# A fused state-space and channel mixer in fp32 split products: V's products moved ahead of most of R's, with the engine orders laid out around it

## The diff under test

TensorE: in the loop V's blocks 0 to 2 stand before R's block 0, V's block 3 after it, and R's blocks 1 to 3 close the step; tile 0 and the last tile are changed alike, and the last product of the kernel is now R's block 3. `v_product` waits for each chunk of K's activation as it comes and for each attention block's sum, where it waited for all four. The gate waits for its own sigmoid only. The orders of SyncE, ScalarE, VectorE and GpSimd are changed around this, and so is the order of the weight loads and splits at the start. No arithmetic instruction is added or removed. The reordered lists of the start, and those of the stretch into the last tile on ScalarE and VectorE, are left out here; they move the same calls by a few places.

```diff
@@ -270,9 +270,9 @@
 
             def last():
                 store(NT - 1, 1, NT // 2 - 1)
+                store(NT, 0, NT // 2)
                 store_block(0)
                 store_block(1)
-                store(NT, 0, NT // 2)
                 store_block(2)
                 store_block(3)
 
@@ -394,10 +394,9 @@
                 if tb == 0:
                     if isinstance(u, int) and u == 0:
                         pe.wait_ge(s_wlo[8], CH)
-                    pe.wait_ge(ka_split, 4 * u + 4)
-                    if after_att:
-                        pe.wait_ge(summed, 4 * u + 8)
-                if not after_att:
+                if after_att:
+                    pe.wait_ge(summed, 4 * u + 5 + tb)
+                else:
                     pe.wait_ge(w_done, 4 * u - 3 + tb)
                 if isinstance(u, int) and u == NT - 1 and tb == TB - 1:
                     pe.wait_ge(w_done, 4 * u + 1)
@@ -405,8 +404,12 @@
                         three(half_bank[:, k], [(cols(ka_hi, f, tb), cols(ka_lo, f, tb), wv_hi[:, f, k], wv_lo[:, f, k])
                                                   for f in range(CH)]).then_inc(v_ready, 1)
                     return
-                three(av_bank[tb][:, :], [(cols(ka_hi, f, tb), cols(ka_lo, f, tb), wv_hi[:, f, :], wv_lo[:, f, :])
-                                          for f in range(CH)]).then_inc(v_ready, 1)
+                for f in range(CH):
+                    if tb == 0:
+                        pe.wait_ge(ka_split, 4 * u + f + 1)
+                    mm = three(av_bank[tb][:, :], [(cols(ka_hi, f, tb), cols(ka_lo, f, tb), wv_hi[:, f, :], wv_lo[:, f, :])],
+                               first=f == 0, last=f == CH - 1)
+                mm.then_inc(v_ready, 1)
 
             def first():
                 keep_clock(0)
...
                 att_h(1, 3)
+                v_product(0, 0)
+                v_product(0, 1)
+                v_product(0, 2)
                 r_product(0, 0)
                 r_product(0, 1)
                 r_product(0, 2)
-                v_product(0, 0)
+                v_product(0, 3)
                 r_product(0, 3)
-                v_product(0, 1)
-                v_product(0, 2)
-                v_product(0, 3)
 
             def step(t, par, j):
                 u = t - 1
                 proj_z(t)
+                proj_b(t)
                 att_x(t, 0)
-                proj_b(t)
                 att_x(t, 1)
                 att_x(t, 2)
+                att_x(t, 3)
                 k_product(u, 0)
                 k_product(u, 1)
                 k_product(u, 2)
                 att_h(t, 0)
                 att_h(t, 1)
                 k_product(u, 3)
-                att_x(t, 3)
                 att_h(t, 2)
                 att_h(t, 3)
+                v_product(u, 0)
+                v_product(u, 1)
+                v_product(u, 2)
                 r_product(u, 0)
+                v_product(u, 3)
                 r_product(u, 1)
                 r_product(u, 2)
                 r_product(u, 3)
-                v_product(u, 0)
-                v_product(u, 1)
-                v_product(u, 2)
-                v_product(u, 3)
 
             def last():
                 u = NT - 1
                 proj_z(NT - 1)
                 att_x(NT - 1, 0)
+                proj_b(NT - 1)
                 att_x(NT - 1, 1)
-                proj_b(NT - 1)
+                att_x(NT - 1, 2)
                 k_product(NT - 2, 0)
                 k_product(NT - 2, 1)
                 k_product(NT - 2, 2)
-                k_product(NT - 2, 3)
                 att_h(NT - 1, 0)
                 att_h(NT - 1, 1)
-                att_x(NT - 1, 2)
+                k_product(NT - 2, 3)
+                att_x(NT - 1, 3)
                 att_h(NT - 1, 2)
-                att_x(NT - 1, 3)
                 r_product(NT - 2, 0)
                 att_h(NT - 1, 3)
                 r_product(NT - 2, 1)
                 r_product(NT - 2, 2)
+                v_product(NT - 2, 0)
+                r_product(NT - 2, 3)
                 t2(NT - 1, 0)
-                r_product(NT - 2, 3)
                 t2(NT - 1, 1)
-                v_product(NT - 2, 0)
+                v_product(NT - 2, 1)
                 t2(NT - 1, 2)
                 t2(NT - 1, 3)
-                v_product(NT - 2, 1)
                 v_product(NT - 2, 2)
                 v_product(NT - 2, 3)
                 k_product(u, 0)
@@ -518,12 +521,12 @@
                 k_product(u, 3)
                 r_product(u, 0, xT_hi, xT_lo)
                 r_product(u, 1, xT_hi, xT_lo)
-                r_product(u, 2, xT_hi, xT_lo)
-                r_product(u, 3, xT_hi, xT_lo)
                 v_product(u, 0, after_att=False)
                 v_product(u, 1, after_att=False)
+                r_product(u, 2, xT_hi, xT_lo)
                 v_product(u, 2, after_att=False)
                 v_product(u, 3, after_att=False)
+                r_product(u, 3, xT_hi, xT_lo)
 
             run(pe, first, step, last)
 
...
@@ -737,52 +740,52 @@
                 load_exp_log()
                 softplus_exp_log(t)
                 u4_block(t - 2, 2)
+                u4_block(t - 2, 3)
                 scale_prev(u, 0, 0)
                 scale_prev(u, 0, 1)
                 scale_prev(u, 0, 2)
                 mix_round(u, 0, 0)
+                mix_round(u, 0, 1)
                 scale_prev(u, 0, 3)
-                mix_round(u, 0, 1)
+                scale_prev(u, 1, 0)
+                decay(t)
                 mix_round(u, 0, 2)
+                mix_round(u, 0, 3)
                 xn_block(t + 1, 1 - par, 0)
-                mix_round(u, 0, 3)
                 xn_block(t + 1, 1 - par, 1)
-                u4_block(t - 2, 3)
-                scale_prev(u, 1, 0)
                 xn_block(t + 1, 1 - par, 2)
-                decay(t)
+                scale_prev(u, 1, 1)
+                xn_block(t + 1, 1 - par, 3)
                 k_relu(u, 0)
-                scale_prev(u, 1, 1)
+                k_relu(u, 1)
                 k_hi(u, 0)
                 k_square(u, 0)
-                xn_block(t + 1, 1 - par, 3)
-                scale_prev(u, 1, 2)
-                k_relu(u, 1)
                 k_hi(u, 1)
+                k_relu(u, 2)
+                k_hi(u, 2)
                 k_square(u, 1)
-                k_relu(u, 2)
-                scale_prev(u, 1, 3)
+                k_square(u, 2)
                 k_relu(u, 3)
-                mix_round(u, 1, 0)
-                mix_round(u, 1, 1)
-                mix_round(u, 1, 2)
-                mix_round(u, 1, 3)
-                sigmoid(u, 0)
-                xT_hi_block(t + 1, 0)
-                k_hi(u, 2)
-                sigmoid(u, 1)
-                k_square(u, 2)
                 k_hi(u, 3)
                 k_square(u, 3)
+                mix_round(u, 1, 0)
+                scale_prev(u, 1, 2)
+                mix_round(u, 1, 1)
+                scale_prev(u, 1, 3)
+                mix_round(u, 1, 2)
+                xT_hi_block(t + 1, 0)
+                mix_round(u, 1, 3)
                 xT_hi_block(t + 1, 1)
-                xT_hi_block(t + 1, 2)
-                sigmoid(u, 2)
+                sigmoid(u, 0)
                 x1n_block(t, par, 0)
                 x1n_block(t, par, 1)
+                xT_hi_block(t + 1, 2)
+                x1n_block(t, par, 2)
+                x1n_block(t, par, 3)
+                sigmoid(u, 1)
+                sigmoid(u, 2)
                 xT_hi_block(t + 1, 3)
                 sigmoid(u, 3)
-                x1n_block(t, par, 2)
-                x1n_block(t, par, 3)
                 u4_block(u, 0)
                 u4_block(u, 1)
 
...
@@ -844,31 +847,31 @@
                 scale_prev(u, 1, 0)
                 scale_prev(u, 1, 1)
                 scale_prev(u, 1, 2)
+                scale_prev(u, 1, 3)
+                k_relu(u, 0)
+                k_relu(u, 1)
+                k_hi(u, 0)
                 shift_last(0)
-                k_relu(u, 0)
-                k_hi(u, 0)
-                scale_prev(u, 1, 3)
-                k_relu(u, 1)
                 k_square(u, 0)
                 k_hi(u, 1)
                 k_square(u, 1)
                 k_relu(u, 2)
+                k_hi(u, 2)
                 k_relu(u, 3)
+                k_hi(u, 3)
+                k_square(u, 2)
+                shift_last(1)
+                u4_block(NT - 2, 0)
+                shift_last(2)
                 sigmoid(u, 0)
-                shift_last(1)
-                k_hi(u, 2)
-                u4_block(NT - 2, 0)
-                k_square(u, 2)
+                shift_last(3)
+                k_square(u, 3)
+                u4_block(NT - 2, 1)
+                u4_block(u - 1, 2)
+                u4_block(u - 1, 3)
                 sigmoid(u, 1)
-                k_hi(u, 3)
-                u4_block(NT - 2, 1)
-                k_square(u, 3)
-                u4_block(u - 1, 2)
                 sigmoid(u, 2)
                 sigmoid(u, 3)
```

(192 more changed lines are left out.)

148 lines of the change are left out of this document (73 added, 75 removed).

## The computation

```python
def reference(x, A, Wb, bb, Wc, bc, Wd, bd, Wdelta, bdelta, W_r, W_k, W_v, mu_r, mu_k):
    n = ln(x)
    delta = softplus(n @ Wdelta + bdelta)                 # 128 wide
    cum = clip(cumsum(delta * -softplus(A), axis=1), -20, 20)
    shifted = concatenate([zeros, cum[:, :-1]], axis=1)
    h = exp(cum) * cumsum(delta * (n @ Wb + bb) * exp(-shifted), axis=1)
    x1 = x + ln(h @ Wc + bc + n @ Wd + bd)

    m = ln(x1)
    prev = concatenate([zeros, m[:, :-1]], axis=1)
    r = sigmoid((mu_r * m + (1 - mu_r) * prev) @ W_r.T)   # "R"
    k = square(relu((mu_k * m + (1 - mu_k) * prev) @ W_k.T))  # "K"
    return x1 + ln(r * (k @ W_v.T))                       # "V"
```

## Baseline

| | before |
|---|---|
| median of 3 runs | 879.64 us (879.26 to 879.83) |
| the profiled execution, its own time | 878.96 us |
| its span | 877.2 us |
| TensorE busy | 865.6 us (99%) |
| VectorE busy | 785.1 us (90%) |
| ScalarE busy | 537.4 us (61%) |
| GpSimd busy | 309.3 us (35%) |
| granted TensorE clock, mean | 0.999 |
| relu (L548), high square (L552), square in place (L555), mean of one | 592, 626, 621 ns |
| sigmoid (L598), mean of one | 595 ns |
| chain that ended last | TensorE 85%, VectorE 6%, GpSimd 3% |

### One profiled run, no edit

How to read it: one execution, slowest core, us unless ns; L and a number is a source line. 1 busy time by engine, 2 the same in 40 slices (tenths; PEclk the granted TensorE clock), 3 DMA queues, 4 the chain that set the end, 5 groups by cost and what they waited for, 6 DMA issues and landing times.

```text
span 877.2 us, 12299 instructions
## 1 busy us (share of the span) xinstructions
PE 865.6 (99%) x3751; PEld 697.6 (80%) x3751; DVE 785.1 (90%) x1419; ACT 537.4 (61%) x869; POOL 309.3 (35%) x479
## 2 busy tenths in 40 slices
PE   9999999999999999999999999999999999999997
PEld 6777878888888888888888888888888888887885
DVE  7999998989989899998999989899898989979675
ACT  5586565747656576564756647586465756647562
POOL 4652415225251333414235242343414335131214
PEclk9999999999999999999999999999999999999999
DMA  9014344233343324344233343334344233431002
GB/s 343 7 47 97 48 97 97 72 87 64 71 90 87 87 65 96 48 96 96 59 89 68 74 93 75 90 75 96 48 91 89 67 87 48 97 49 48 1 1 96
DMA packets 254999, 68.74 MB, mean 78 GB/s; under 512 B 237440, under 2 KB 237440, under 8 KB 254464
## 3 DMA queue, kind: packets, MB, share of 16 engines
q1 hardware_dynamic: 254976, 68.46, 34.1%
HBM read 22.29 MB, written 16.78 MB: 45 GB/s over the span
## 4 chain that ended last, share of the span: by engine, by line
PE 85%; DVE 6%; POOL 3%; SPq 2%; DVEq 1%; issue 1%; ACT 1%; DMA 1%; POOLq 0%
PE av L288 13%; PE av L290 13%; PE av L289 13%; PE kr L288 13%; PE kr L289 13%; PE kr L290 13%; PE bb L289 1%; PE bb L288 1%; PE zb L288 1%; PE bb L290 1%; PE zb L289 1%; PE zb L290 1%; SPq L195 1%; DVEq L881 1%; SPq L219 1%
## 5 line engine op out<-in xcount | busy, mean ns | idle before, releaser
L1384 POOL TENSOR_TENSOR smalls<-smalls 128x2 f32<-128x2 f32 (+2 forms) x118 | 46.7, 396 | 426.9 <-DVE smalls L882 425.9
L880 DVE BATCH_NORM_STATS2 smalls<-x 128x6 f32<-128x512 f32 x192 | 129.2, 673 | 3.8 <-DMA x<-in_x_dram 2.6
L1439 POOL TENSOR_TENSOR x<-x,sig 128x512 f32<-128x512 f32 x60 | 83.5, 1404 | 105.4 <-ACT sig L558 105.3
L1386 POOL TENSOR_TENSOR smalls<-smalls 128x2 f32<-128x2 f32 (+2 forms) x118 | 108.2, 917 | 9.2
L558 ACT ACTIVATE sig<-sig,smalls 128x512 f32<-128x512 f32 x60 | 47.1, 806 | 100.6 <-POOL smalls L1395 100.6
L288 PE MATMUL kr<-mix_hi,wk_hi 128*128 128x512 f32 x256 | 101.1, 395 | 1.5 <-DVE mix_lo L986 1.5
L288 PE MATMUL av<-wv_hi,ka_hi 128*128 128x512 f32 (+1 forms) x260 | 102.0, 392 | 0.0
L289 PE MATMUL av<-wv_lo,ka_hi 128*128 128x512 f32 (+1 forms) x260 | 101.8, 392 | 0.0
L290 PE MATMUL av<-wv_hi,ka_lo 128*128 128x512 f32 (+1 forms) x260 | 101.8, 392 | 0.0
L288 PE MATMUL av<-wd_hi,xT_hi 128*128 128x512 f32 x256 | 101.2, 395 | 0.0
L289 PE MATMUL av<-wd_lo,xT_hi 128*128 128x512 f32 x256 | 101.1, 395 | 0.0
(11 more groups left out here) (138 smaller groups left out, 1930.6 us busy)
## 6 DMA issues: line engine op xcount, KB each, us to landing
x<-in_x_dram SPq DMA_DIRECT2D x15, 1024.0 KB, 5.1
out_dram<-x SPq DMA_DIRECT2D x15, 1024.0 KB, 4.3
xTs<-xn SPq DMA_DIRECT2D x224, 64.0 KB, 2.3
x1T<-x1n SPq DMA_DIRECT2D x224, 64.0 KB, 2.3
x<-in_x_dram SPq DMA_DIRECT2D x4, 256.0 KB, 3.2
x<-in_w_d_dram SPq DMA_DIRECT2D x1, 1024.0 KB, 7.5
xTs<-in_w_v_dram SPq DMA_DIRECT2D x1, 1024.0 KB, 11.9
x<-in_w_k_dram SPq DMA_DIRECT2D x1, 1024.0 KB, 13.8
```

What stands on the lines that cost most here:

```text
L880: v.bn_stats(stats[:, kind, tb % 2, :], in_ap).then_inc(bn[kind], 1)
L1384: g.tensor_tensor(vare[:, kind, s], mv[:, kind, s, 1], epsilon[:, 0:blocks], ALU.add).then_inc(ve[kind], 1)
L1386: g.tensor_tensor(rstd[:, kind, s], vare[:, kind, s], mhalf[:, 0:blocks], ALU.pow).then_inc(rs[kind], 1)
L1439: g.tensor_tensor(x1[:, par, tb, :], x1[:, par, tb, :], sig[:, tb, :], ALU.add).then_inc(y_done, 1)
```

## Forecast, written ahead of the run

The prediction took the loop, from 85 to 780 us, to be bound by TensorE's unchanged matmul count, so only the ends could win. Its terms, +1.3 -0.2 -0.3 +0.8 = +1.6, gave 881.2 us, range 878.5 to 885.0.

## Timing with the edit

Run time went up by 0.53%.

| | before | changed |
|---|---|---|
| median | 879.58 us (4 runs, 879.26 to 879.83) | 884.24 us (4 runs, 882.67 to 885.59) |
| ratio to before, 95% interval | | 1.0053 [1.0041, 1.0066] |
| the profiled execution, its own time | 878.96 us | 882.67 us |
| its span | 877.2 us | 880.9 us |
| TensorE busy | 865.6 us | 866.7 us |

The changed kernel is slower by 4.7 us. The profiled execution is the fastest of its four; its span is 3.7 us longer than before.

What follows compares the result with a forecast made beforehand.

Steps and rivals of the forecast that it cites:

- tail: After the last matmul: the last block's sigmoid and both half gates now stand behind it, 1.3 us more.
- start: Up to 60 us: VectorE is near full with the same work reordered, so TensorE's 2.6 us of waits shift: -0.2 us.
- wait near 790: TensorE's 0.3 us wait for mixed chunks near 790 us may go, as normalised blocks are turned earlier: -0.3 us.
- stalls in the loop: V's fourth chunk waits for relu, squares and subtraction after K, nearly covered by matmuls: 0.8 us over 14 tiles.
- way to the other side: Loop stays gapless; the start's VectorE order returns 2 us of 2.6 and more: 877.6 us; faster had chance 0.2.
- margin of a few tenths: At V's fourth chunk in the loop: about 3.5 us of matmuls cover relu, squares and subtraction by a few tenths.

## Looking back

### Why the prediction was right in direction and short in size

The change moved V's products ahead of most of R's and re-ordered every engine around that. It took the kernel from 879.58 to 884.24 us, +4.7 us; forecast were 881.2 us, with 878.5 to 885.0 as the range and slower as the likeliest outcome. The forecast added a tail of +1.3 us, a start of -0.2, a wait near 790 us of -0.3 and stalls in the loop of +0.8; the traced executions show +1.35, -0.4, -0.5 and +3.3, 3.7 us together. Slower was right, and the tail with it; that the time still lies inside the range is luck, as the largest term was four times its forecast and came from a place that the forecast did not look at. (Its way to the other side, 877.6 us, lies outside its own range.)

**Main cause.** In the loop VectorE now makes K's mix at the time at which GpSimd adds the result to x, and waits for it, so that K's first product waits in five even steps. From the projection of the third tile to that of the last, the loop grew from 688.5 to 691.8 us, 3.3 us of the 3.7 by which the traced span grew. Five steps took 53.53 to 53.58 us where their neighbours took 53.00 (2.8 us in all); the rest, 0.05 us in nearly every step, is not explained. What shows the cause: with GpSimd's additions cut to one column, and VectorE's order as changed, every step from the fourth tile's on took 53.00 us, and the kernel 881.28 us, 3.0 less. With VectorE's input term moved out of the way instead, the fourth mix took 1.80 us in place of 1.29 and ended no earlier, and the pauses stayed (883.23 us). Free of additions that mix takes 0.74 us. With decay steps and input term both put back on VectorE, and the decay on ScalarE, these pauses went too, but ScalarE then stood 3.08 us in front of its decay with K's relu behind it, and the kernel took 890.75 us.

What brought the mix there was the order. Decay steps and input term, 1.9 us of work, went ahead of the mixes, and VectorE enters a step later: the last gate of the step before starts 1.47 us behind the next projection, where it was 0.20. That gate did not wait for its sigmoid, which was done 0.67 us earlier; VectorE had stood 0.60 us for a cast of ScalarE behind the last sigmoid but one, and then worked without a gap. The addition itself stands where it stood in an even step, 15.4 us behind the step's projection against 15.5 before.

The fourth mix is delayed in odd steps as well (1.29 us), at no cost: there the low part of K's second chunk is ready 1.5 us before its matmul is due, in even steps 0.4 us after. Before the change it was ready 2.1 and 0.9 us before. Even steps are later, because VectorE stands 0.40 us at the head of the loop, which runs two steps at a time, and then meets two more additions: a small multiplication took 1.05 us for 0.13, its scan 1.79 for 1.29. That makes 1.8 us that an odd step doesn't have. Before the change an even step had 0.39 us and a small multiplication of 0.87 us for 0.13, but no delayed scan. The step of tile 14 has the same order but is written out behind the loop: there VectorE did not stand, the small multiplication took 0.17 us and the scan 1.28, and the step took 53.00 us although its fourth mix had 1.28 us too.

The Trainium skill says, in "SBUF — State Buffer", section "Who interferes with whom", that a VectorE instruction with two inputs in SBUF and a GpSimd instruction that reads SBUF block each other whole, whichever is issued second. By that rule the trace agrees: scan and mix, with two SBUF inputs, ended 1.09 and 0.55 us after the addition did, their own 1.28 and 0.74 us less 0.2. The other way round, an addition that began in the middle of a scan (260.41 us, the scan from 259.68 to 260.97) took 1.66 us for 1.30 and ended 1.10 us after the scan. A gate, one of whose inputs is in PSUM, overlapped an addition before the change (199.35 to 200.04 us, the addition from 199.73) and both kept their time, 0.69 and 1.3 us.

**The tail: +1.3 forecast, +1.35 measured in the trace.** The argument was that sigmoid and both half gates now stand behind the last matmul. From that matmul to the end 7.85 us passed, where it had been 6.5. The chain of the changed kernel in the tail, with the sigmoid at its head:

```profile
872.82 0.24 PE kr L290
...
873.09 0.61 ACT xn L601
...
874.87 0.33 DVE xn L1036
```

With the last two products exchanged it was 6.15 us, and the kernel took 881.76 us. This step was right; the exchange gave 1.7 us back, more than was lost.

**The start: -0.2 forecast, -0.4 in the traced execution, but it varies.** The argument was that VectorE's work, and not TensorE's waits, sets the end of the start. It fits that execution: TensorE began its first projection 1.5 us later and was 0.4 us ahead at the third. What the prediction did not see is that ScalarE's first cast of R's weights now stands ahead of tile 0's decay and waits for a load. In six traces with that order the wait for the load was 0.30, 0.52, 0.88, 1.56, 1.67 and 2.04 us, TensorE's wait at tile 0's first product with the state 0, 0, 0, 1.80, 1.88 and 3.04, and the third projection started at 92.6, 92.7, 92.3, 94.7, 95.7 and 96.2 us. In the last three the low part of the state was subtracted while GpSimd subtracted on the weights, and took 1.66 to 1.81 us; in the first three GpSimd came to that work after it, and it took 0.69. The six kernels are not all alike (one has its start changed, five differ elsewhere or not at all), so this is a reading of their traces and no test. With the cast behind the decay, V's last block last and the input term moved (which changed nothing in the loop), the kernel took 880.21 us and its ten runs lay 1.4 us apart, where the four of the changed kernel lay 2.9 apart. That this is where the median lies 1.6 us above the traced execution is likely but was not isolated: the cast was never moved alone.

**The wait near 790: -0.3 forecast.** It went, and the stretch from the last projection to the last matmul shortened by 0.5 us.

**The loop: +0.8 forecast, +3.3 measured.** This is the step that failed. It put the stalls at V's fourth chunk, where relu, squares and subtraction have about 3.5 us. There TensorE never waited. The low part was there 0.6 us before its matmul, so the margin of a few tenths was right for that place. The pauses stood at the second chunk of K's first product in the step, which the forecast did not look at, five of them of 0.53 to 0.58 us, and they came with an engine, GpSimd, that is busy 34% of the time and was left out of the sum. So the term is wrong in its place and its cause, and not only in its size.

### What to carry to other kernels

An instruction that was held up by another engine showed as busy and long, not as idle (1.29 us for 0.74): where an order is changed, compare the duration of the same row in neighbouring steps, and look at what GpSimd does in just those tenths. In a loop without gaps, measure a step from the start of one matmul to that of the same matmul a step later, since idle time hid half of each pause here (0.27 of 0.54 us). And a delay counts only where it eats up a margin: ask for each input of the engine that limits how long before its use it is ready (here 0.9 us before the change and 0.4 us too late after it), and not only for the input that the change is about. Work that waits for a load is best kept behind the chain that the first tile needs: with 0.9 us of waiting or less the third projection started by 92.7 us, with 1.56 or more at 94.7 us or later.

### What the runs showed of the hardware that was not expected

After TensorE stood 3.04 us at the first state product its granted clock fell: 0.54 from 30 to 32 us and 0.60 from 32 to 34, near half of full speed, 1.2 for 2.4 GHz, then 1.00 again. That was with the order of the start put back. With GpSimd's additions cut to one column, a wait of 1.88 us was followed by 0.55 and 0.59 in the same two stretches; with the decay steps put back, one of 1.80 us by 1.00. A pause at the start can thus cost again behind it, or not, in nearly the same case.

A step of 228 matmuls took 52.95 us before and 53.00 in every kernel with the new order, also where TensorE never waited in it. The 0.05 us lie in no one place: the mean distance from one matmul's start to the next was 232.2 ns before and 232.5 after. What they come from was not tested.
